# The next image's tokens, norm, q, k and v made in the stretch of the transposed scores, in a small vision transformer block

**Profiler page.** One profiled execution on the slowest core, in us unless ns is written; L12 is line 12 of the kernel. 1 busy time (PEld: TensorE's weight loads), 2 busy tenths in 40 slices (PEclk: granted clock), 3 DMA queues, 4 the chain that ended last, 5 costly groups with the idle time before them and its releaser, 6 DMA issues.

```text
span 288.1 us, 4609 instructions
## 1 busy us (share of the span) xinstructions
PE 220.6 (77%) x1696; PEld 179.5 (62%) x1696; DVE 168.7 (59%) x396; ACT 143.4 (50%) x275; POOL 104.0 (36%) x98
## 2 busy tenths in 40 slices
PE   0618318669735999999859988999769789969996
PEld 0508203245523778759857776599757655959995
DVE  1575948957535676436974774357759700665424
ACT  1213901325300647597565175786553868639362
POOL 6027399930000117163314240725206500333341
PEclk9999855558965699999997799999999999999999
DMA  7694960000592000000680100002921000001001
GB/s 213 229 419 151 133 63 2 2 2 0 104 123 43 0 4 0 6 0 2 126 93 2 36 5 2 0 2 57 144 20 39 3 2 2 0 2 36 3 0 36
DMA packets 10237, 15.18 MB, mean 53 GB/s; under 512 B 1040, under 2 KB 9496, under 8 KB 9832
## 3 DMA queue, kind: packets, MB, share of 16 engines
q1 hardware_dynamic: 9640, 13.68, 22.5%
q0 software_dynamic: 144, 0.39, 1.1%
q10 hardware_dynamic: 432, 0.83, 1.0%
HBM read 7.45 MB, written 1.05 MB: 30 GB/s over the span
## 4 chain that ended last, share of the span: by engine, by line
PE 54%; DVE 15%; DMA 12%; issue 6%; ACT 5%; SPq 4%; POOL 1%; ACTq 0%; DVEq 0%; POOLq 0%
PE bank L983 21%; DMA k_st<-piece 10%; PE bank L1214 8%; PE bank L1109 5%; PE bank L1061 5%; DVE neg_max L735 5%; SPq L263 4%; PE bank L1220 4%; PE bank L1093 4%; PE bank L1004 3%; DMA x_raw<-xT_dram 2%; ACT stage_i L484 2%; DVE m_rem L749 2%; PE bank L1175 1%; DVE m_piece L745 1%
## 5 line engine op out<-in xcount | busy, mean ns | idle before, releaser
L341 POOL TENSOR_TENSOR g_lo<-stage_o,g_hi 128x512 fp32r<-128x512 f32 x31 | 40.7, 1312 | 95.1 <-ACT g_hi L532 69.5
L735 DVE TENSOR_REDUCE neg_max<-bank 128x2 f32<-128x512 f32 x64 | 41.8, 684 | 20.9 <-PE bank L1061 20.5
L484 ACT ACTIVATE stage_i<-bank 128x512 f32<-128x512 f32 x64 | 34.6, 594 | 21.9 <-PE bank L1093 21.9
L1061 PE MATMUL bank<-k_st,q_st 96*128 96x256 bf16 x128 | 26.4, 328 | 24.5 <-DMA k_st<-piece 20.7
L983 PE MATMUL bank<-x2T_hi,wi_hi 128*128 128x256 f32 x128 | 39.0, 305 | 0.0
L983 PE MATMUL bank<-x2T_lo,wi_hi 128*128 128x256 f32 x128 | 37.3, 291 | 0.0
L983 PE MATMUL bank<-x2T_hi,wi_lo 128*128 128x256 f32 x128 | 37.2, 291 | 0.0
L526 ACT ACTIVATE stage_o<-bank,cols 128x256 f32<-128x256 f32 x64 | 26.8, 474 | 15.1 <-PE bank L983 14.9
L1061 PEld LDWEIGHTS bank<-k_st,q_st 96*128 96x128 bf16 x128 | 10.7, 110 | 35.5 <-DMA k_st<-piece 21.6
L1214 PE MATMUL bank<-wo_hi,g_hi 128*128 128x256 f32 x128 | 27.9, 300 | 0.4 <-DVE stage_o L765 0.4
L765 DVE SCALAR_TENSOR_TENSOR stage_o<-bank,gate,stage_o 128x256 f32<-128x256 f32 x46 | 20.1, 478 | 13.4 <-PE bank L1220 13.4
(11 more groups left out here) (137 smaller groups left out, 447.9 us busy)
## 6 DMA issues: line engine op xcount, KB each, us to landing
q_st<-piece SPq DMA_DIRECT2D x24, 128.0 KB, 3.7
k_st<-piece SPq DMA_DIRECT2D x21, 128.0 KB, 5.9
stage_i<-w_in_dram SPq DMA_DIRECT2D x1, 2048.0 KB, 9.9
stage_o<-w_out_dram SPq DMA_DIRECT2D x1, 2048.0 KB, 14.1
x_raw<-xT_dram SPq DMA_DIRECT2D x4, 336.0 KB, 5.2
stage_a<-w_attn_dram SPq DMA_DIRECT2D x1, 1032.0 KB, 8.8
out_dram<-stage_o SPq DMA_DIRECT2D x3, 256.0 KB, 2.2
rowp<-row_params_dram ACTq DMA_DIRECT2D x1, 384.0 KB, 6.0
```

The lines of the kernel that those rows point to most:

```text
L341: pool.tensor_tensor(g_lo[e % 2][:], g[e % 2][:], g_hi[e % 2][:].bitcast(F32), ALU.subtract).then_inc(s_glo, 1)
L484: act.activation(probs[:, h % (2 * G), :, :], both(ps_t[h % 2]), ACT.Exp, scale=SCALE).then_inc(s_exp, 1)
L735: dve.tensor_reduce(neg_max[:, :, h], both(ps_s[h % 2]), AX, ALU.max, negate=True).then_inc(s_max, 1)
L1061: mm = pe.matmul(half(ps_s[h % 2], tt), q_st[0:MROW, h, tt * P:(tt + 1) * P], k_st[0:MROW, h, :], start=True, stop=True)
```

**Old kernel.**

| what | value |
|---|---|
| time, median of 3 runs (lowest, highest) | 288.44 us (287.83, 288.60) |
| the profiled execution's own time | 290.25 us |
| its span in the profile | 288.1 us |
| mean granted TensorE clock | 0.899 |
| TensorE matmuls busy | 220.6 us, 77% |
| VectorE busy | 168.7 us, 59% |
| ScalarE busy | 143.4 us, 50% |
| GpSimd busy | 104.0 us, 36% |
| chain that ended last | PE 54%, DVE 15%, DMA 12%, issue 6%, ACT 5%, SP queue 4% |

**Reference program.**

```
def block(x):                                    # x (4, 5, 128, 128) f32
    h = layernorm(patchify(x, 8) @ W) * gamma    # tokens: 4 images x 256 tokens x 256
    z = layernorm(h)
    zn = layernorm(z) * ln_w + ln_b
    q, k, v = heads(zn @ W_qkv + b_qkv)          # 16 heads of 16
    attn = softmax(q @ k^T / 4)
    h = h + z + (attn @ v) @ W_proj + b_proj
    x2 = layernorm(h)
    p = softmax(x2 @ router_w); top 2 of 8 experts
    h = h + sum over the 2 experts e of
        p_e * (gelu(x2 @ w_in[e] + b_in[e]) @ w_out[e] + b_out[e])
    return h
```

**Modification.** In turns 1 and 2 the front of the next image is moved ahead. On TensorE `tok` goes ahead of the first transposed score, the transposes of zn behind pair 4, the product of q behind pair 7, the product of k behind the last `pv`, and the product of v behind `on_transposes`. ScalarE writes znT behind exponential 10, q behind exponential 15 (ahead of the table load for gelu) and k behind `o_out`, ahead of gelu 4. VectorE splits zn and cuts q's pieces ahead of `normalise`, k's ahead of `oT_low`, and writes v right behind it; `attn_out` has no pieces in its middle any more. The transposes of the maxima of later images go to `ps_t[1]` and `ps_s[1]` in place of `ps_x`, and their waits change with that.

```diff
+        def ps_max(b, hh):
+            return ps_x if 2 * b + hh <= 2 else (ps_t, ps_s)[hh][1]
...
-                act.activation(m_row[:], ps_x[0:3 * H // 2, 0:N], ACT.Copy).then_inc(s_mrow, 1)
+                act.activation(m_row[:], ps_max(b, hh)[0:3 * H // 2, 0:N], ACT.Copy).then_inc(s_mrow, 1)
...
                         exp(t, h)
                         if h == (1 if t else 3):
                             max_rows_out(t, 1)
+                        if front and h == 10:
+                            znT_out(t + 1)
+                        if front and h == 15:
+                            qk_out(t + 1, 0)
...
                 if now:
                     o_out(t)
-                if moe:
-                    gelu(t - 1, 4)
-                if front:
-                    znT_out(t + 1)
-                if now:
-                    oT_high(t)
-                if moe:
-                    gelu(t - 1, 5)
-                if front:
-                    qk_out(t + 1, 0)
-                if moe:
-                    gelu(t - 1, 6)
                 if front:
                     qk_out(t + 1, 1)
+                if moe:
+                    gelu(t - 1, 4)
+                if now:
+                    oT_high(t)
+                if moe:
+                    gelu(t - 1, 5)
+                if moe:
+                    gelu(t - 1, 6)
                 if now:
                     x2T_high(t)
...
+                if front:
+                    zn_split(t + 1)
+                    pieces(t + 1, 0)
                 if now:
                     normalise(t)
                 if moe:
                     add_expert(t - 1, 3)
                 if front:
-                    zn_split(t + 1)
+                    pieces(t + 1, 1)
                 if now:
                     oT_low(t)
+                if front:
+                    v_out(t + 1)
                 if moe:
                     add_expert(t - 1, 4)
                 if now:
-                    attn_out(t, (lambda b=t + 1: pieces(b, 0)) if front else (lambda: head_max(1, 0)) if t == 0 else None)
+                    attn_out(t, (lambda: head_max(1, 0)) if t == 0 else None)
...
-                if front:
-                    pieces(t + 1, 1)
...
-                if front:
-                    v_out(t + 1)
...
                 if b >= 2:
-                    pe.wait_ge(s_mrow, 2 * b)
+                    pe.wait_ge(s_vaug, b)
+                if b == 2:
+                    pe.wait_ge(s_mrow, 3)
...
-                if hh == 1:
-                    pe.wait_ge(s_mrow, 2 * b + 1)
-                elif b < 2:
-                    pe.wait_ge(s_qkf, 3 * b + 1)
-                else:
-                    pe.wait_ge(s_vaug, b + 1)
+                if b + hh == 0:
+                    pe.wait_ge(s_qkf, 1)
+                elif b == 0:
+                    pe.wait_ge(s_mrow, 1)
+                elif 2 * b + hh == 2:
+                    pe.wait_ge(s_qkf, 4)
                 for tt in range(NT):
-                    mm = pe.matmul(ps_x[0:3 * H // 2, tt * P:(tt + 1) * P],
+                    mm = pe.matmul(ps_max(b, hh)[0:3 * H // 2, tt * P:(tt + 1) * P],
...
                 heads(14)
+                if front:
+                    tok(t + 1)
...
-                        if pair == 1 and front:
-                            tok(t + 1)
...
                         if pair == 4 and moe:
                             layer1(t - 1, 5)
+                        if pair == 4 and front:
+                            zn_transposes(t + 1)
+                        if pair == 7 and front:
+                            qk_product(t + 1, 0)
                         if pair in (3, 5, 7):
                             pv(t, pair // 2 - 1)
                     pv(t, G - 1)
...
+                if front:
+                    qk_product(t + 1, 1)
...
                 if now:
                     o_transposes(t)
+                if moe:
+                    layer1(t - 1, 6)
+                if now:
+                    on_transposes(t)
                 if front:
-                    zn_transposes(t + 1)
-                if moe:
-                    layer1(t - 1, 6)
-                if now:
-                    on_transposes(t)
+                    v_product(t + 1)
                 if moe:
                     layer2(t - 1, 4)
-                if front:
-                    qk_product(t + 1, 0)
                 if now:
                     projection(t)
...
-                if front:
-                    qk_product(t + 1, 1)
...
-                if front:
-                    v_product(t + 1)
```

More of the change, by code:

```diff
@@ L588, in _ @@
                     o_out(t)
+                if front:
+                    qk_out(t + 1, 1)
                 if moe:
                     gelu(t - 1, 4)
-                if front:
-                    znT_out(t + 1)
                 if now:
@@ L596, in _ @@
                     gelu(t - 1, 5)
-                if front:
-                    qk_out(t + 1, 0)
                 if moe:
                     gelu(t - 1, 6)
-                if front:
-                    qk_out(t + 1, 1)
                 if now:
```

**After the run.** New time over old: 0.9872, so faster.

| | before | after |
|---|---|---|
| time, median (lowest, highest), 11 runs each | 288.72 us (285.86, 291.04) | 284.42 us (283.31, 286.53) |
| ratio to before, 95% interval | | 0.9872 (0.9844 to 0.9899) |
| the profiled execution's own time | 290.25 us | 284.46 us |
| its span, mean granted clock | 288.1 us, 0.899 | 282.2 us, 0.909 |

The kernel is 3.7 us faster by the ratio (2.9 to 4.5 us). 285.6 us was predicted. Both programs do the same work up to turn 1's first transposes of the maxima, so the traces are compared from there. I call the starts of the first transposes of the maxima of turns 1, 2 and 3 M1, M2 and M3.

A forecast was written before the change was run, and what follows sets the result against it. TensorE was taken to bound turns 1 and 2, broken by waits. The terms, 2.5 + 1.5 - 0.8 - 1.8 = 1.4 us a turn, 2.8 us for both, gave 288.4 - 2.8 = 285.6 us, range 282.4 to 289.0.

The forecast's parts named there:

- the gain at the stack: Turn's tail: q and k cut 6 to 8 us earlier, so TensorE's wait for the stacked k goes, minus 2.5 us.
- the maxima's wait: Ahead of the maxima's transposes: tok runs while VectorE cuts the maxima, minus about 1.5 of 1.6 us a turn.
- the wait at gelu 4: Behind o_transposes: ScalarE's writes of q and k delay gelu 4 and expert layer 6, plus 1.8 us a turn.
- given back at x2: Tail without its filler products: TensorE's wait for x2 grows from 1.2 to about 2 us, plus 0.8 a turn.
- the 2 us beyond which the prediction saw the kernel slower: Tail: o_out slips by more than its 2 us, 290.4 us at 1 us lost a turn; slower had chance 0.18.

**Why the prediction was right, and where it was not.**

The prediction was 285.6 us, from 1.4 us gained in each of two turns; measured were 284.42 us and, in a second set of runs, 285.54, so 3.7 and 3.3 us by the ratios (2.9 to 4.5 and 2.2 to 4.3). The direction held, and so did the thought that the gain at the stack would mostly be given back. That the number came near is partly luck. Two terms were mis-sized in opposite directions (the maxima's wait, counted in a turn that has none: 1.5 us too much; the wait at gelu 4, three times too large: 1.2 us a turn too much given back), some 0.9 us a turn of new losses was not in the sum, and the gain that was timed holds a microsecond or more that the traces at the full clock don't show.

**The main cause.** TensorE does the same work in both kernels and idles less. At the full clock, turns 1 and 2 together became 2.2 us shorter: turn 2 went from 56.85 us to 54.91, with TensorE's idle time down from 7.6 to 5.1 us, and turn 1 from 61.6 to 61.3. Most of turn 2's gain, 1.41 us, came with tok alone moved ahead of the transposed scores: it fills the 1.59 us in which TensorE had waited for VectorE to cut the maxima. With tok put back in the finished kernel, the whole gain vanished (288.60 us, ratio 1.0007), though q and k were still stacked early. tok has to be early for a second reason too: with tok late, TensorE waited 1.0 us for zn, whose transposes now stand in the transposed scores.

**Predicted: 2.5 us a turn from the stacked k.** Right as far as the wait goes. With half of k's transfers left out and the old order kept, each turn was 2.6 us shorter, so the wait hid no other. In the kernel after, the last transfer of k is issued 11 us before the scores that need it, where it was 5.4 us. The pieces came even earlier than the 6 to 8 us that were forecast: counted from turn 2's first transposes of the maxima, q's last piece was cut 10.4 us earlier and k's 8.

**Predicted: 1.5 us from the maxima's wait, in each turn.** Right in turn 2 (1.41 us) and wrong in turn 1. The wait was read in turn 2 and taken twice, while the transposes at 112.60 us in the old trace show no wait at all. In turn 1 half of the scores are made in the turn before, and experts' products stand between the last scores and these transposes, so VectorE has its time without tok. With tok alone moved, turn 1 took 61.7 us against 61.6. For both turns this term was 1.4 us and not 3.0.

**Predicted: 0.8 us a turn given back at x2, 1.8 behind `o_transposes`.** The waits that came were 0.54 us more for x2 (1.18 to 1.72) and 0.56 us for gelu 4; with k's write moved behind gelu 4, the latter was gone and turn 2 took 54.14 us in place of 54.91. The wait for the exponentials grew by half a microsecond, 0.2 us of it with tok's move alone and 0.3 us with the rest, and TensorE's busy time for the same products rose by 0.6 us. The sum had neither. In turn 2 the new place of q, k and v gave back 2.1 of the stack's 2.6 us (these four come to 2.0), not far from the 2.6 predicted, but the term at gelu 4 was three times too large. ScalarE began `o_out` 16.42 us behind the second transposes of the maxima, where it had been 14.66: the slip is 1.8 us and stayed under the 2 us beyond which the prediction saw the kernel slower. With q's write ahead of it, the table load for gelu took 1.28 us, and the next instruction began 0.02 us behind it. The Trainium skill, "ScalarE: Activation LUTs", section "What ACT_TABLE_LOAD costs", gives about 1283 ns for the load, which this trace has as its mean, and 1380 ns more for a drain; in the rows the load at 183.26 us begins 0.01 us behind the end of q's write and the next instruction follows at 184.56, so no such drain is seen on either side of it, and the rows decide here.

**What the sum left out: the granted clock.** With the time lost to a lower clock taken off, the two turns from turn 1's first transposes of the maxima to turn 3's take 118.4 us before and 116.2 after, a gain of 2.2 us. The times say 3.3 and 3.7. The traces show where about another microsecond can lie. From those transposes on, the kernel before lost 3.8 and 3.1 us in two traces to a granted clock below 1.00, and the kernel after 3.0 and 1.4. The kernel with tok put back points the same way: in its trace the two turns are 1.7 us longer than before at the full clock, and yet its time is the old kernel's (ratio 0.9965 to 1.0048, so at most 1.4 us longer). In the old kernel it fell over the scores that follow the stack's wait, to a mean of 0.72 over 12 us in the first trace:

```profile
151.18:163.34 12.16, 11.60 (x65) 9.88 (x66) 6.57 (x13) 4.51 (x10) 3.76 (x3) 0.72 0.07 23
```

The Trainium skill, "TensorE: Matmul & The Clock Gate", section "HAM oscillation — how this bites in real kernels", holds that a TensorE that idles while it waits for DMA can be put back to its lower clock. Three of the four starts of turns 2 and 3 in the old kernel's traces agree. The fourth (turn 3 of the first trace, at 1.00 behind the same wait of 2.5 us) does not. With tok alone moved, which keeps the wait, turn 2's scores ran at 0.88 and turn 3's at 1.00, and only 1.5 us were lost in all. In the new kernel the clock fell without any wait for DMA: in turn 1's tail in the first trace, and in the last 34 us of both, each time over the 5 us behind TensorE's wait of 1.7 us for x2. Turn 1's tail, first trace:

```profile
142.50:147.71 5.21, 4.55 (x22) 4.13 (x22) 2.29 (x5) 2.35 (x6) 1.27 (x1) 0.67 0.00 0
```

The same wait for x2 in turn 2 was followed by 1.00 in both traces. So the order of the work is shown to gain 2.2 us; that it also spares clock fits the rest, but two traces of each kernel don't settle it, and the cause of the remaining 1.1 to 1.5 us stays open.

**What to carry to other kernels.**

A wait read in one turn of a loop is to be looked up in each turn before it is multiplied: turns with another neighbourhood have other waits. Work moved into a wait paid nearly in full here (1.41 of 1.59 us), while work moved out of a tail that used it as filler gave back most of what its earlier result gained (2.1 of 2.6 us); the worth of a wait can be had by itself by taking away its cause and keeping the order. An early consumer needs an early producer: here one product, put back alone, undid the whole change.

**What the hardware showed that I had not expected.**

From turn 1's first transposes of the maxima on, one and the same program lost different times to the granted clock in its two traces, and at different places: the kernel before 3.8 and 3.1 us, the kernel after 3.0 and 1.4. In the kernel before, the stretch from a turn's first scores to its first transposes of the maxima took 12.16 us at 1.00, 13.70 at a mean of 0.88 and 15.93 at 0.79. Two kernels are best compared over stretches that ran at the same clock in both.
